# Attention products moved to later MLP up chunks and between the query and key products, with a new softmax order and table loads by one-element activations

### Which function is being tuned?

```python
def layer(x, adj_mask, ...):                 # x (64, 128, 256), adj_mask (64, 128, 128)
    nx = layernorm(x, ln1_g, ln1_b)
    q, k, v = heads(nx @ Wq + bq), heads(nx @ Wk + bk), heads(nx @ Wv + bv)
    scores = einsum('bhqd,bhkd->bhqk', q, k) / sqrt(32)
    attn = softmax(where(adj_mask, scores, -1e9), axis=-1)
    x = x + merge(attn @ v) @ Wo + bo
    nx = layernorm(x, ln2_g, ln2_b)
    return x + gelu(nx @ W1 + b1, approximate=False) @ W2 + b2
```

### Which lines change?

TensorE runs four up chunks before the first `attend` where it ran one, and two more before the second. The last projections and `attend(i, 3)` move out of the up chunks: `project(i, 2)` and `attend(i, 3)` stand between the query products and the key products, `project(i, 3)` behind the keys. SyncE fetches a graph's probabilities right behind its own sends. DVE takes the squares of graph 0 ahead of the minima of graph 2, those of graph 2 ahead of the last inverse, moves the low part of `x2T` and the second half of `x2_hat` into the softmax, and the squares of graph 3 behind the first `attn_lo`. ACT copies the high part of `x2T` ahead of the last four exponentials, and starts the softmax and the gelus each with an activation of one column (`load_table`), which brings in the table of that function. The loads of `x` and `adj` are split, GpSimd interleaves its small additions with the layer norm, and the last cycle lays the down products between the last attentions, in other PSUM banks.

```diff
+LAST_DOWN_BANKS = (0, 1, 7, 6)
...
@@ -235,46 +243,37 @@
             load_weight(stage_c[:, :, :], W2, wc_in)
             load_x_res(0, 0, 0)
             load_x_res(0, 1, 2)
-            load_group(1, G)
+            load_x(1, G)
+            load_adj(1, G)
             send_blocks(0, 1)
             for j in range(G):
                 if j < 3:
                     send_blocks(j + 1, j + 2)
                 fetch_probs(0, j, j - G + 1)
+            load_x(2, 2 * G)
             load_x_res(1, 0, G)
-            load_group(2, 2 * G)
+            load_adj(2, 2 * G)
             load_x_res(1, 1, G + 2)
-            send_blocks(0, G + 1)
             for j in range(G):
-                if j < 3:
-                    send_blocks(j + 1, G + j + 2)
+                send_blocks(j, G + j + 1)
                 fetch_probs(1, j, j + 1)
             with sp.Fori(1, NG - 2) as i:
                 two_ahead = sp.snap(i * G + 2 * G)
                 ahead = [sp.snap(i * G + G + 2 * pair) for pair in range(2)]
                 behind = [sp.snap(i * G - G + j) for j in range(G)]
+                load_x(i + 2, two_ahead)
                 load_x_res(i + 1, 0, ahead[0])
-                load_group(i + 2, two_ahead)
+                load_adj(i + 2, two_ahead)
                 load_x_res(i + 1, 1, ahead[1])
-                send_blocks(0, i * G + G + 1)
-                send_blocks(1, i * G + G + 2)
-                fetch_probs(i + 1, 0, i * G + 1)
-                store(i - 1, 0, behind[0])
-                send_blocks(2, i * G + G + 3)
-                fetch_probs(i + 1, 1, i * G + 2)
-                store(i - 1, 1, behind[1])
-                send_blocks(3, i * G + G + 4)
-                fetch_probs(i + 1, 2, i * G + 3)
-                fetch_probs(i + 1, 3, i * G + 4)
-                store(i - 1, 2, behind[2])
-                store(i - 1, 3, behind[3])
+                for j in range(G):
+                    send_blocks(j, i * G + G + j + 1)
+                    fetch_probs(i + 1, j, i * G + j + 1)
+                    store(i - 1, j, behind[j])
             last = NG - 1
             load_x_res(last, 0, last * G)
             load_x_res(last, 1, last * G + 2)
-            send_blocks(0, last * G + 1)
             for j in range(G):
-                if j < 3:
-                    send_blocks(j + 1, last * G + j + 2)
+                send_blocks(j, last * G + j + 1)
                 fetch_probs(last, j, last * G - G + j + 1)
                 store(last - 2, j, (last - 2) * G + j)
             for m in (last - 1, last):
...
@@ -443,33 +442,31 @@
                 last.then_inc(bias_mm, 1)
             def up_and_attend(i, m, with_next):
-                mlp_up(m, 0)
+                for f in range(4):
+                    mlp_up(m, f)
                 wait(pe, y_ok, Y_START + m * G - 1)
                 attend(i, 0)
-                mlp_up(m, 1)
-                mlp_up(m, 2)
+                mlp_up(m, 4)
+                mlp_up(m, 5)
                 wait(pe, y_ok, Y_START + m * G)
                 project(i, 0)
                 attend(i, 1)
-                mlp_up(m, 3)
-                mlp_up(m, 4)
+                mlp_up(m, 6)
+                if with_next:
+                    transpose_x(i + 1)
+                mlp_up(m, 7)
                 project(i, 1)
                 attend(i, 2)
-                mlp_up(m, 5)
-                if with_next:
-                    transpose_x(i + 1)
-                mlp_up(m, 6)
-                project(i, 2)
-                attend(i, 3)
-                mlp_up(m, 7)
             def cycle(i):
                 m = i - 1
                 wait(pe, max_ok, i * G * KC + G * KC)
                 up_and_attend(i, m, True)
-                q_k(i + 1, m, (0,))
+                q_k(i + 1, m, (0, 1))
+                project(i, 2)
+                attend(i, 3)
+                q_k(i + 1, m, (2, 3))
                 project(i, 3)
-                q_k(i + 1, m, (1, 2, 3))
                 values(i + 1, (0,))
                 wait(pe, h_ok, m * FC + FC)
                 scores(i + 1, 0)
...
@@ -504,13 +501,15 @@
                 i, m = NG - 1, NG - 2
                 wait(pe, max_ok, i * G * KC + G * KC)
                 up_and_attend(i, m, False)
+                mlp_down(m, 0, LAST_DOWN_BANKS)
+                project(i, 2)
+                attend(i, 3)
+                mlp_down(m, 1, LAST_DOWN_BANKS)
                 project(i, 3)
-                mlp_down(m, 0)
-                wait(pe, x2_ok, i * G + G)
-                mlp_down(m, 1)
-                mlp_down(m, 2)
+                mlp_down(m, 2, LAST_DOWN_BANKS)
+                wait(pe, y_ok, Y_START + m * G + 2)
                 mlp_transpose(i)
-                mlp_down(m, 3)
+                mlp_down(m, 3, LAST_DOWN_BANKS)
                 for f in range(FC):
                     if f < 4:
                         wait(pe, h_ok, m * FC + 4 + (f + 1))
...
@@ -586,7 +585,11 @@
                 wait(act, h_ok, m * FC + (f + 1))
                 act.copy(h_hi[:, f, :], h_f32[:, f, :]).then_inc(h_hi_ok, 1)
+            def load_table(function):
+                act.activation(table_out[:, :], table_in[:, :], function)
+
             def softmax(i):
+                load_table(ACT.Exp)
                 value(i, 0)
                 value(i, 1)
                 exps(i, 0, 0)
...
@@ -594,40 +597,42 @@
                 exps(i, 0, 1)
                 exps(i, 1, 0)
                 exps(i, 1, 1)
-                for j in (2, 3):
-                    for c in range(KC):
-                        exps(i, j, c)
-
-            def hidden(i, m, with_next):
+                exps(i, 2, 0)
+                exps(i, 2, 1)
+                exps(i, 3, 0)
+                if not (isinstance(i, int) and i == 0):
+                    copy_T(i - 1, x2T_hi, X2T, pe_x2T, x2T_hi_ok)
+                exps(i, 3, 1)
+
+            def hidden(i, m):
+                load_table(ACT.Gelu)
+                for f in range(3):
+                    gelu(m, f)
+                    hidden_hi(m, f)
+                gelu(m, 3)
                 attn_hi(i, 0)
-                gelu(m, 0)
-                hidden_hi(m, 0)
-                gelu(m, 1)
-                hidden_hi(m, 1)
-                attn_hi(i, 1)
-                gelu(m, 2)
-                hidden_hi(m, 2)
-                gelu(m, 3)
                 hidden_hi(m, 3)
-                attn_hi(i, 2)
                 gelu(m, 4)
                 hidden_hi(m, 4)
                 gelu(m, 5)
-                if with_next:
-                    copy_T(i + 1, xT_hi, XT, pe_xT, xT_hi_ok)
+                attn_hi(i, 1)
                 hidden_hi(m, 5)
                 gelu(m, 6)
-                attn_hi(i, 3)
+
+            def cycle(i):
+                m = i - 1
+                hidden(i, m)
+                copy_T(i + 1, xT_hi, XT, pe_xT, xT_hi_ok)
                 hidden_hi(m, 6)
                 gelu(m, 7)
+                attn_hi(i, 2)
                 hidden_hi(m, 7)
-
-            def cycle(i):
-                hidden(i, i - 1, True)
-                for b in range(2 * KC):
-                    q_k(i + 1, b)
+                q_k(i + 1, 0)
+                q_k(i + 1, 1)
+                attn_hi(i, 3)
+                q_k(i + 1, 2)
+                q_k(i + 1, 3)
                 softmax(i + 1)
-                copy_T(i, x2T_hi, X2T, pe_x2T, x2T_hi_ok)
             def first_cycle():
                 copy_T(1, xT_hi, XT, pe_xT, xT_hi_ok)
...
@@ -636,11 +641,15 @@
                 for j in range(G):
                     attn_hi(0, j)
                 softmax(1)
-                copy_T(0, x2T_hi, X2T, pe_x2T, x2T_hi_ok)
             def last_cycle():
                 i, m = NG - 1, NG - 2
-                hidden(i, m, False)
+                hidden(i, m)
+                hidden_hi(m, 6)
+                gelu(m, 7)
+                attn_hi(i, 2)
+                hidden_hi(m, 7)
+                attn_hi(i, 3)
                 copy_T(i, x2T_hi, X2T, pe_x2T, x2T_hi_ok)
                 for f in range(FC):
                     gelu(i, f, False)
...
@@ -809,53 +819,46 @@
                 maxima(i, 0, 0, m)
                 maxima(i, 0, 1, m)
                 maxima(i, 1, 0, m)
-                inverse(i, 0, 0)
                 maxima(i, 1, 1, m)
                 last_value(i)
+                inverse(i, 0, 0)
+                x2_hat_b(i - 1)
                 inverse(i, 0, 1)
                 end(m, 0)
                 inverse(i, 1, 0)
+                prob_squares(i, 0)
                 maxima(i, 2, 0, m)
+                inverse(i, 1, 1)
                 maxima(i, 2, 1, m)
-                prob_squares(i, 0)
-                inverse(i, 1, 1)
+                end(m, 1)
                 maxima(i, 3, 0, m)
+                prob_squares(i, 1)
+                inverse(i, 2, 0)
                 maxima(i, 3, 1, m)
-                end(m, 1)
-                inverse(i, 2, 0)
-                prob_squares(i, 1)
                 inverse(i, 2, 1)
-
```

(119 more changed lines are left out.)

### What does the profiler show before the change?

How to read it: one execution, slowest core, us unless ns; L and a number is a source line. 1 busy time by engine, 2 the same in 40 slices (tenths; PEclk the granted TensorE clock), 3 DMA queues, 4 the chain that set the end, 5 groups by cost and what they waited for, 6 DMA issues and landing times.

```text
span 800.8 us, 19668 instructions
## 1 busy us (share of the span) xinstructions
PE 703.6 (88%) x5820; PEld 607.9 (76%) x5820; DVE 468.9 (59%) x2147; ACT 516.7 (65%) x1560; POOL 455.3 (57%) x508
## 2 busy tenths in 40 slices
PE   4747499898989989898998989899998989899898
PEld 4536479687877968687886978778796878779697
DVE  5563756557575665757565665747566575756430
ACT  3442777666676857667686766767676666768533
POOL 2340765564756556575665557566555657565643
PEclk9957699999999999999999999999999999999999
DMA  8035342716344371724436172542528163341700
GB/s 252 5 98 155 93 146 69 224 43 196 96 112 137 84 207 43 213 78 134 133 80 192 44 234 56 157 131 74 178 56 235 43 189 102 106 143 39 211 27 27
DMA packets 86546, 96.99 MB, mean 121 GB/s; under 512 B 18432, under 2 KB 78080, under 8 KB 86528
## 3 DMA queue, kind: packets, MB, share of 16 engines
q1 hardware_dynamic: 83440, 96.63, 41.1%
q10 hardware_dynamic: 3088, 0.14, 0.3%
HBM read 54.80 MB, written 41.94 MB: 121 GB/s over the span
## 4 chain that ended last, share of the span: by engine, by line
PE 50%; DMA 14%; DVE 13%; ACT 13%; issue 5%; SPq 3%; POOL 1%; DVEq 0%; ACTq 0%; POOLq 0%
PE ps L296 37%; DMA pT<-blocks_dram 13%; ACT prob L569 9%; DVE prob L736 5%; PE ps L367 5%; DVE prob_blocks L753 4%; SPq L209 3%; PE ps L354 2%; ACT L569 2%; PE ps L303 2%; ACT kT L557 1%; DMA g2c<-in_L_gnn_ln_g 1%; PE ps L402 1%; DVE row_min L736 1%; PE ps L400 1%
## 5 line engine op out<-in xcount | busy, mean ns | idle before, releaser
L569 ACT ACTIVATE prob<-prob,row_min 128x128 f32<-128x128 f32 x512 | 197.9, 392 | 5.6 <-DVE row_min L736 5.4
L994 POOL TENSOR_TENSOR h_lo<-prob,h_hi 128x512 fp32r<-128x512 f32 x128 | 161.8, 1298 | 66.6 <-ACT h_hi L587 65.9
L983 POOL TENSOR_TENSOR prob<-prob,inv_sum 128x512 f32<-128x512 f32 x128 | 131.9, 1042 | 111.2 <-DVE inv_sum L744 109.0
L400 PE MATMUL ps<-w_hi,h_hi 128*128 128x256 f32 x512 | 147.1, 287 | 0.0
L402 PE MATMUL ps<-w_hi,h_lo 128*128 128x256 f32 x512 | 144.2, 282 | 0.1
L401 PE MATMUL ps<-w_lo,h_hi 128*128 128x256 f32 x512 | 144.0, 281 | 0.0
L736 DVE CUSTOM_DVE_ANT_0 prob<-ps,mask 128x128 f32<-128x128 f32 x512 | 112.1, 284 | 37.7 <-PE ps L354 35.0
L296 PE MATMUL ps<-x2T_hi,w_hi 128*128 128x512 f32 x256 | 115.1, 450 | 9.7 <-ACT x2T_hi L551 7.8
L575 ACT CAST oT_hi<-ps 128x256 fp32r<-128x256 f32 x64 | 23.9, 373 | 129.0 <-PE ps L367 129.0
L296 PE MATMUL ps<-x2T_hi,w_lo 128*128 128x512 f32 x256 | 105.5, 412 | 0.0
L582 ACT ACTIVATE prob<-ps,ff_bias 128x512 f32<-128x512 f32 x128 | 88.3, 690 | 16.5 <-PE ps L296 15.9
(11 more groups left out here) (85 smaller groups left out, 1432.4 us busy)
## 6 DMA issues: line engine op xcount, KB each, us to landing
blocks_dram<-prob_blocks SPq DMA_DIRECT2D x256, 128.0 KB, 2.4
pT<-blocks_dram SPq DMA_DIRECT2D x64, 512.0 KB, 4.6
x_in<-in_x SPq DMA_DIRECT2D x16, 512.0 KB, 3.7
x_res<-in_x SPq DMA_DIRECT2D x32, 256.0 KB, 3.2
out<-y_out SPq DMA_DIRECT2D x64, 128.0 KB, 3.6
pT<-in_L_gnn_W SPq DMA_DIRECT2D x2, 1024.0 KB, 10.1
adj_in<-in_adj SPq DMA_DIRECT2D x16, 64.0 KB, 3.3
stage_a<-in_L_gnn_Wq SPq DMA_DIRECT2D x1, 256.0 KB, 5.5
```

The source lines that it names most:

```text
L400: pe.matmul(ps[:, bank, 0:H], h_hi[:, f, rows], w2_hi[:, f, :], start=(f == 0), stop=False)
L569: last = act.activation(prob[:, j, h, :], prob[:, j, h, :], ACT.Exp, bias=row_min[:, j, h:h + 1], scale=-1.0, accum_out=row_sum[:, j, h:h ...
L983: nc.gpsimd.tensor_tensor(prob[:, j, hs, :], prob[:, j, hs, :], inv_sum[:, j, hs].unsqueeze(2).broadcast_to([P, R, S]), ALU.mult).then_inc ...
L994: nc.gpsimd.tensor_tensor(h_lo[:, f, :], h_f32[:, f, :], h_hi[:, f, :], ALU.subtract).then_inc(h_lo_ok, 1)
```

### How fast was the old version?

| | |
|---|---|
| median of 3 runs | 802.16 us (798.62 to 802.59) |
| the profiled execution: its own time | 802.67 us |
| its span | 800.8 us |
| mean granted TensorE clock | 0.955 |
| PE busy | 703.6 us (88%) |
| ACT busy | 516.7 us (65%) |
| DVE busy | 468.9 us (59%) |
| POOL busy | 455.3 us (57%) |
| chain that ended last, by engine | PE 50%, DMA 14%, DVE 13%, ACT 13%, issue 5%, SPq 3% |

### What was predicted before the run?

A ring through softmax and DRAM, ending in PE's wait for pT, bounds the loop; then PE does. A gain of 3.8 us in 14 cycles, 53 us, with 2 us off for the ends: 802 - 51 = 751 us, range 742 to 770.

### Faster or slower?

The kernel now needs 7.3% less time.

| | before | changed |
|---|---|---|
| median | 802.38 us (798.62 to 802.71) | 743.11 us (742.77 to 743.46) |
| span of the profiled execution | 800.8 us | 741.6 us |
| cycle of the loop | 46.10 us | 41.88 us |

The ratio is 0.9267, 95% interval 0.924 to 0.9293. On the chip of a later experiment the same two kernels took 746.16 and 800.49 us, a ratio of 0.9316 (0.9299 to 0.9334).

What follows compares the result with a forecast made beforehand.

Steps and rivals of the forecast that it cites:

- The bound before: Loop: ring of scores, softmax, squares, DRAM trip and attend, ending in PE's wait for pT, 43.0 us in all.
- Two causes: Both ends of the pT wait: three more up chunks before the first attend, at least 3.69 us, and an earlier fetch.
- The earlier fetch: SyncE's queue: graph 0's fetch no longer stands behind graph 1's squares, which end 2.1 us before that fetch starts.
- The table load: ScalarE softmax: the exponentials' table load of 1.28 us moves ahead of the wait for the values.
- The gain of a cycle: Loop cycle: from 46.10 us to 41.76 + 0.5 = 42.3 us, a gain of 3.8 us in each of 14 cycles.
- The ends: First and last cycles: a change of nothing to 2 us.
- The clock: In some cycles it fell to 0.83 behind the pT wait; without the gap it was expected to stay up.
- The way to slower that was feared: Graph 3's exponentials and squares wait, freeing gelus and scores' buffers later: 5 us added per cycle, 819 us; slower 0.04.

### Why was the prediction right?

The prediction was 751 us, 742 to 770, and the kernel took 743.11 us on the first chip, and 746.16 us beside 800.49 us on another. The direction and the main mechanism held; two of the steps counted as parts of it brought nothing, and the sizes of the cycle and of the ends were off.

**The bound before: right.** It read a ring through the softmax and DRAM that ended in a wait for pT in front of the attention. PE waited 43.0 us for pT in 23 waits; after the change it waited 1.1 us, once, in the last cycle, and the cycle of the loop fell from 46.10 to 41.88 us, with PE idle for 0.35 us of it instead of 4.34 us.

**Two causes were named as acting together; one carries most of it.** The main cause of the gain is the placement: four up chunks ahead of the first attend, instead of one. With the placement, and softmax, x2T copies, fetches and table loads in their old order, the kernel took 752.02 us against 800.79 us, 48.8 us of the 54.3 us that the full change gained on such a chip (800.49 - 746.16), and no wait for pT was left. There the fetch of graph 0 started 0.03 us behind the up chunks, as in the kernel before, so pT came no earlier against them; the attend stood 5.85 us behind their start, where it had waited 2.20 us and started 3.87 us behind it. (The split loads and GpSimd's order stayed as changed in this run, and none undoes them alone.) With everything but the placement it took 779.29 us, 21.5 us less than before. The two parts overlap (48.8 + 21.5 = 70.3 us), because each ends the same wait for pT.

**The earlier fetch: right in the queue, worth nothing beside the placement.** With only the old fetch order the changed kernel took 747.74 us (744.21 to 748.72), not distinct from 746.16 us, with a cycle of 41.87 us. pT of graph 0 was then fetched 6.2 us ahead of its attend instead of 8.5 us, and a fetch lands in 3.7 us. What the softmax order adds to the placement is 0.4 us a cycle: with the old order the cycle was 42.27 us, and TensorE waited 0.57 us for row minima in front of the second scores of a group instead of 0.23 us.

**The table load: the step failed.** It was counted as shortening the ring. In the kernel before it did stand in the ring, with the first exponential 0.02 us behind it. But in the changed kernel its place no longer mattered: without the two one-column activations that kernel took 746.31 us, the same as with them (746.16 us). The load of 1.28 us fell into a wait of ScalarE for the row minima, which still had 0.25 us to go when the load was over. The Trainium skill, page "ScalarE: Activation LUTs", section "What ACT_TABLE_LOAD costs", gives about 1283 ns for the load and about 2.66 us for a switch with its drain. The trace agrees with the 1283 ns, but not with the longer figure: from the end of the copy ahead of the load to the start of the first exponential it took 1.56 us here, 0.25 us of it the wait for minima, and 1.32 us in the kernel before.

**The gain of a cycle: too small by 0.4 us.** Forecast was 42.3 us as PE's busy 41.76 us and 0.5 us of small waits. Measured were 41.53 and 0.35 us. Over 13 cycles the difference of 0.42 us is 5.5 us. The 4.34 us that TensorE idled before became 0.35 us; the biggest wait left is the 0.23 us for row minima.

**The ends: mis-sized both ways.** The sum counted 14 full cycles and took off 2 us for the first and last cycles. The first cycle, from the scores of group 1 to those of group 2, had been only 44.43 us before and was 43.83 us after, so it gave 0.60 us and not 3.8 us; in a second run of the changed kernel it was 42.82 us. The last stretch gave 0.40 us in the first run and lost 1.1 us in the second (70.72 against 69.65 us). And 3.45 us came ahead of the loop, most of it by luck: the second run had its first loop scores at 80.57 us instead of 76.98 us, as before (80.43 us). Between the second and the third score products TensorE was busy for 27.60 us with 190 matmuls there, at a granted clock of 0.62, where the first run had 24.84 us at 0.68. The spans of the two runs differ by 4.0 us: 3.6 us ahead of the loop (0.8 us of it of open cause), less 1.0 us in the first cycle, and 1.5 us in the last stretch, at a clock of 0.97 against 1.00. The Trainium skill, page "TensorE: Matmul & The Clock Gate", section "Part 1: The HAM clock gate", calls the number of slow matmuls at a kernel's start "run-variable". Two traces of one kernel differ here too, though from 37 us on and in the last 50 us.

**The clock: right.** Before, it fell to 0.83 over the 10.2 us around some waits for pT, at an unchanged cycle of 46.10 us. After, it is 1.00 from 125 to 697 us. With everything but the placement it did cost time in the loop: two up chunks and a projection took 5.16 us behind a wait of 1.70 us for the low part of the attention output, against 3.70 us at full clock, and that cycle took 44.97 us where the next took 44.00 us.

**The way to slower that was feared did not come.** It was that the gelus and the buffers of the scores come free later. In a cycle of the changed kernel TensorE's only listed wait was 0.23 us for row minima in front of scores, and the gelus waited 0.7 us, for TensorE's products. The exponentials of graph 3 behind the copies of x2T, and its squares behind the first attention's low part, left pT of graph 3 about 1.5 us ahead of its attend (fetch at 404.21 us, 3.7 us to land, attend at 409.39 us).

### What carries over to other kernels?

When an engine waits for a round trip whose data come late by a few microseconds, move independent work of the same engine ahead of the first use, until it outweighs the longest wait: here 5.8 us of matmuls in front of a trip for which TensorE had waited up to 2.6 us at a time. The moved work also covers the next wait in line (here VectorE's layer norm statistics), which shortening the trip alone would only have uncovered. Count the loop's gain from its steady cycle, but take the first cycle and the prologue from the trace separately, and do not credit a gain ahead of the loop to the change until a second run of the same kernel shows it.

### What did the runs show of the hardware?

- The granted clock of the prologue differed between two runs of the same program: the same 190 matmuls kept TensorE busy for 24.84 us at 0.68 and for 27.60 us at 0.62. The loop started 3.6 us later for it and for 0.8 us of another, open cause, and from the scores of group 2 on it ran 2.5 us later.
- A wait of 1.70 us for a projection was followed in one cycle by a fallen clock (0.91 over 20 us, 5.16 us for 18 matmuls) and in the next, at the same place, by a full one (1.00). The same wait went with a cycle of 44.97 us and with one of 44.00 us.
- A function table loaded in front of an activation that has to wait anyway for other data cost nothing: 746.31 against 746.16 us, at 1.28 us a load.
